# Two attention layers: the running maximum in two buffers with one fold, denominators in the low banks, and work moved across the stage boundaries

## The edit

- The running maximum has two buffers instead of three. The first two key tiles' SBUF copies are joined by one maximum (`join_copies`) in the step of group 1; key tile 3 is compared with the copy of key tile 2. At the block's end there is one fold instead of two.
- GpSimd's shift of group 4 waits for the join of the block two ahead.
- The split of group 3's shift gives DVE 304 of the 384 queries instead of 208.
- The transposed denominators go to banks 0 to 2 instead of 3 to 5 and the spread ones to banks 0 to 2 instead of 0, 2 and 4, and what comes before them waits for the copy of the second key tile, not the third. Where no block follows, banks 4 and 5 are used.
- The next stage's output projection of the first chunk is computed in the last blocks of the attention stage (`first_out_tiles`), in banks 0 to 3.
- The embedding table, built by DVE and GpSimd at the start of the second QKV stage, is gone: the row part is added on the way out of PSUM and the column part in a second DVE operation.
- The input loads are halved, and the loads of the query and key weights are split in two.

```
-SHIFT_DVE = 208
+XH = 2
+SHIFT_DVE = [208, 208, 208, 304, 208, 208]
+OUT_AHEAD = {(0, 2): (0,), (0, 3): (1,), (2, 2): (2,), (2, 3): (3,)}
+JOIN_BEHIND = 4
...
-    if j == 0:
-        dve.wait_ge(gn["x_in"][n], 16)
+    if j % (JB // XH) == 0:
+        dve.wait_ge(gn["x_in"][n][j * XH // JB], 16)
...
-            if out_proj:
-                pe.wait_ge(w_in[out_proj["w_at"]], 16)
-                out_tiles(0, 0)
-            pe.wait_ge(w_in[qkv["w_at"]], 16)
...
+                        if is_block(i, 0) and m % CT == 0:
+                            pe.wait_ge(w_in[qkv["w_at"][m // CT]], 16)
...
-        @block.gpsimd
-        def _(pool):
-            if emb:
-                pool.wait_ge(emb_copied, 1)
-                for m in range(1, MT, 2):
-                    add_embedding(nc.gpsimd, m).then_inc(emb_pool, 1)
...
+            def add_cols(i, m):
+                half, mt = divmod(m, CT)
+                dve.wait_ge(qk_read, MT * i + m + 1)
+                nc.vector.tensor_tensor(image(qk[half][:, mt, :]), image(qk[half][:, mt, :]), emb_cols(m), ALU.add)\
+                    .then_inc(qk_out, 1)
...
-                            nc.vector.tensor_tensor(qk[half][:, mt, :], qk_bank(m), emb_of(i, m), ALU.add)\
-                                .then_inc(qk_out, 1)
+                            nc.vector.tensor_tensor(image(qk[half][:, mt, :]), image(qk_bank(m)), emb_rows(i, m),
+                                                    ALU.add).then_inc(qk_read, 1)
+                            if m > 0:
+                                add_cols(i, m - 1)
+                            if m == MT - 1:
+                                add_cols(i, m)
...
+        def turned_den(t):
+            if live(t + 3):
+                return psum[:, 0:3, CH:512]
+            return psum[:, 4, 0:CH].rearrange("p (r x) -> p r x", r=3)
+
+        def spread_part(t, r):
+            return psum[:, r, CH:512] if live(t + 3) else psum[:, 5, r * P:(r + 1) * P]
...
+            def first_out_tiles(tiles):
+                pe.wait_ge(ahead["w_in"], 16)
+                pe.wait_ge(ahead["att_in"], 16)
+                for m in tiles:
+                    w = [ahead["w"][:, c, m * P:(m + 1) * P] for c in range(CT)]
+                    out_projection(nc, psum[:, m, 0:CH], w, ahead["att"]).then_inc(ahead["out_mm"], 1)
+
             def body(t, par):
                 for c in range(KC):
                     spare_free(t, c)
                     if c == BROADCAST_AT and not before(t, 1) and live(t - 1):
                         broadcast_max(t - 1, c)
                     if c == DEN_TURN_AT and not before(t, 3) and live(t - 3):
-                        bank_free(t, c, 2)
+                        bank_free(t, c, 1)
                         turn_den(t - 3)
                     if c == DEN_SPREAD_AT and not before(t, 3) and live(t - 3):
-                        bank_free(t, c, 2)
+                        bank_free(t, c, 1)
                         spread_den(t - 3)
...
                     if live(tv):
                         weigh(tv, pv, cv)
+                    if not live(t) and (t - NB, c) in OUT_AHEAD:
+                        bank_free(t, c, 2)
+                        first_out_tiles(OUT_AHEAD[t - NB, c])
+                    if live(tv):
                         add_keys(tv, pv, cv)
...
                     pool.wait_ge(dve_shifted, group(t, c))
-                    shift_part(nc.gpsimd, par, c, SHIFT_DVE, CH).then_inc(pool_shifted, 1)
+                    if c == JOIN_BEHIND and live(t + 2):
+                        pool.wait_ge(maxed, maxed_count(t + 2, 2))
+                    shift_part(nc.gpsimd, par, c, SHIFT_DVE[c], CH).then_inc(pool_shifted, 1)
...
             def maximum(t, par, s):
-                r = run[s % 3]
+                r = run[s % 2]
                 dve.wait_ge(scored, scored_count(slot(t, s)))
-                if s < 6:
-                    dve.wait_ge(copied, slot(t, s - 3))
-                    if not before(t, 1):
-                        dve.wait_ge(folded, 2 * t)
-                    other = prob[par][:, :, s - 3, :]
+                if s == 3:
+                    dve.wait_ge(copied, slot(t, 2))
+                    other = prob[par][:, :, 2, :]
                 else:
-                    dve.wait_ge(maxed, maxed_count(t, s - 3))
+                    dve.wait_ge(maxed, maxed_count(t, s - 2))
                     other = r[:, :, :]
...
+            def join_copies(t, par):
+                dve.wait_ge(copied, slot(t, 1))
+                if not before(t, 1):
+                    dve.wait_ge(folded, t)
+                nc.vector.tensor_tensor(run[0][:, :, :], prob[par][:, :, 0, :], prob[par][:, :, 1, :], ALU.max)\
+                    .then_inc(maxed, 1)
 
             def fold_slots(t):
...
                 nc.vector.tensor_tensor(fold[:, :, :], run[0][:, :, :], run[1][:, :, :], ALU.max).then_inc(folded, 1)
-                dve.wait_ge(folded, 2 * t + 1)
-                nc.vector.tensor_tensor(fold[:, :, :], fold[:, :, :], run[2][:, :, :], ALU.max).then_inc(folded, 1)
...
+                        if c == 1 and k == 0 and live(t):
+                            join_copies(t, par)
                         if c > 0 and live(t):
                             maximum(t, par, 3 * c + k)
```

More of the change, by code:

```diff
@@ L53, in norm_buffers @@
         gn[name + "_sem"] = ctx.enter_context(nc.semaphore(name))
-    gn["x_in"] = [ctx.enter_context(nc.semaphore(f"x_in{n}")) for n in range(N)]
+    gn["x_in"] = [[ctx.enter_context(nc.semaphore(f"x_in{n}_{h}")) for h in range(XH)] for n in range(N)]
     return gn
@@ L140, in load_x @@
                 b, c = divmod(n, CT)
-                sp.dma_start(gn["x"][:, c, b * HW:(b + 1) * HW],
-                             x_d[c * P:(c + 1) * P, b * HW:(b + 1) * HW]).then_inc(gn["x_in"][n], 16)
+                for h in range(XH):
+                    tokens = slice(b * HW + h * HW // XH, b * HW + (h + 1) * HW // XH)
+                    sp.dma_start(gn["x"][:, c, tokens], x_d[c * P:(c + 1) * P, tokens]).then_inc(gn["x_in"][n][h], 16)
             for n in range(CT):
@@ L196, in qkv_stage @@
         qk_out = sem("qk_out")
+        qk_read = sem("qk_read") if emb else qk_out
         v_done = sem("v_done")
@@ L223, in pairs_of_chunks, with image, emb_rows, emb_cols @@
             pair(NCH // 2 - 1, True)
[L225 to L229, removed]
+        def image(x):
+            return x.rearrange("p (h w) -> p h w", w=SIDE)
+        def emb_rows(i, m):
+            return bufs["emb_parts"][:, m, bass.ds(i % JB * (CH // SIDE), CH // SIDE)].unsqueeze(2)\
+                .broadcast_to([P, CH // SIDE, SIDE])
+        def emb_cols(m):
+            return bufs["emb_parts"][:, m, SIDE:2 * SIDE].unsqueeze(1).broadcast_to([P, CH // SIDE, SIDE])
         @block.sync
@@ L285, in out_tiles @@
                     out_projection(nc, out_bank(m), w, att[p]).then_inc(out_mm, 1)
+            if out_proj:
+                pe.wait_ge(w_in[out_proj["w_at"]], 16)
+                pe.sem_inc(out_mm, CT)
             if emb:
@@ L303, in pair @@
                     for m in range(MT):
+                        if is_block(i, 0) and m % CT == 0:
+                            pe.wait_ge(w_in[qkv["w_at"][m // CT]], 16)
                         if m >= 4:
-                            pe.wait_ge(qk_out, MT * i + m - 3)
+                            pe.wait_ge(qk_read, MT * i + m - 3)
                         elif m == 0 and not is_block(i, 0):
-                            pe.wait_ge(qk_out, MT * i)
+                            pe.wait_ge(qk_read, MT * i)
                         for c in range(CT):
@@ L375, in input_chunk @@
                     if out_proj:
-                        dve.wait_ge(out_mm, CT * i + c + 1)
-                        d = nc.vector.scalar_tensor_tensor(out=xc[p][:, c, :], in0=out_bank(c),
+                        if is_block(i, 0):
+                            dve.wait_ge(out_proj["early"]["out_mm"], c + 1)
+                        else:
+                            dve.wait_ge(out_mm, CT * i + c + 1)
+                        d = nc.vector.scalar_tensor_tensor(out=xc[p][:, c, :],
+                                                           in0=psum[:, c, 0:CH] if is_block(i, 0) else out_bank(c),
                                                            scalar=out_proj["bias"][:, c:c + 1], in1=res[p][:, c, :],
@@ L384, in input_chunk @@
                     d.then_inc(xc_ready, 1)
+            def add_cols(i, m):
[3 more added lines that the diff above has]
+                    .then_inc(qk_out, 1)
+            input_chunk(0, 0)
             if emb:
                 dve.wait_ge(emb_copied, 1)
[L388 to L393, removed]
             def pair(it, last):
@@ L400, in pair @@
                         if emb:
-                            if is_block(i, 0):
-                                dve.wait_ge((emb_dve, emb_pool)[m % 2], m // 2 + 1)
-                            elif mt == 0:
```

(66 more changed lines are left out.)

12 lines of the change are left out of this document (4 added, 8 removed).

## The program it belongs to

```
def _L0_conv_ref(x, gn_w, gn_b, qkv_w, qkv_b, proj_w, proj_b):   # x: (2, 512, 48, 48), fp32, 8 heads
    xn = _group_norm(x, gn_w, gn_b)                              # 32 groups
    y = jnp.einsum('oc,bchw->bohw', qkv_w, xn) + qkv_b[None, :, None, None]
    qkv = y.reshape(bx * HEADS, d, 3, n)                         # d = 64, n = 2304
    q, k, v = (qkv[:, :, 0, :], qkv[:, :, 1, :], qkv[:, :, 2, :])
    w_attn = jax.nn.softmax(jnp.einsum('ncq,nck->nqk', q, k * scale), axis=2)
    a = jnp.einsum('nqk,nck->ncq', w_attn, v).reshape(bx, cx, hx, wx)
    out = jnp.einsum('oc,bchw->bohw', proj_w, a) + proj_b[None, :, None, None]
    return out + x

def _L1_conv_ref(hidden_states, Wq, Wk, Wv, Wout, bout):
    emb = get_embeddings(...)          # 32 rows that depend on h only, 32 that depend on w only
    qk_hs = jnp.concatenate([hidden_states, emb], axis=1)
    q = qk_hs @ Wq; k = qk_hs @ Wk; v = v_hs @ Wv
    attn = jax.nn.softmax(jnp.einsum('bhqd,bhkd->bhqk', q, k) * scale, axis=-1)
    o = (attn @ v) @ Wout + bout
    return o + hidden_states

x = _L0_conv_ref(x, ...)
x = _L1_conv_ref(x, ...)
```

## Baseline

| | before |
|---|---|
| time, median of 3 | 4221.59 us |
| the profiled execution's own time, its span | 4219.53 us, 4217.8 us |
| mean granted TensorE clock | 0.993 |
| busy: PE / DVE / ACT / POOL | 4099.4 (97%) / 3278.0 (78%) / 2763.7 (66%) / 1773.6 (42%) us |
| output projection, PE L176, 384 matmuls (768 records) | 252.9 us busy |
| running maximum, DVE L856, 1440 | 1057.8 + 256.8 us busy |
| shift, DVE L589, 576; POOL L589, 564 | 972.1 us; 1752.6 us busy |
| pair of key tiles, DVE L870, 564 | 534.4 us busy |

### Profiler output for the unedited kernel

How to read it: one execution, slowest core, us unless ns; L and a number is a source line. 1 busy time by engine, 2 the same in 40 slices (tenths; PEclk the granted TensorE clock), 3 DMA queues, 4 the chain that set the end, 5 groups by cost and what they waited for, 6 DMA issues and landing times. The chain is left out here.

```text
span 4217.8 us, 88347 instructions
## 1 busy us (share of the span) xinstructions
PE 4099.4 (97%) x30024; PEld 1901.6 (45%) x30024; DVE 3278.0 (78%) x4032; ACT 2763.7 (66%) x3557; POOL 1773.6 (42%) x572
## 2 busy tenths in 40 slices
PE   7999999999999999998999989999999999999989
PEld 4554344444444444444555544444444444444445
DVE  3111999999999999997322239999999999999962
ACT  1112888888888888886000018888888888888840
POOL 0000455555555555553100005555555555555520
PEclk9999999999999999999999999999999999999999
DMA  4112000101000000011333220101000000000116
GB/s 176 75 75 94 10 27 19 37 13 32 20 28 22 22 23 26 26 49 51 118 102 127 97 95 9 31 20 32 19 28 24 22 22 26 24 21 30 42 47 215
DMA packets 157932, 208.41 MB, mean 49 GB/s; under 512 B 9008, under 2 KB 144304, under 8 KB 156848
## 3 DMA queue, kind: packets, MB, share of 16 engines
q1 hardware_dynamic: 137712, 179.28, 12.9%
q10 hardware_dynamic: 20160, 28.32, 1.8%
HBM read 113.19 MB, written 94.37 MB: 49 GB/s over the span
## 5 line engine op out<-in xcount | busy, mean ns | idle before, releaser
L589 POOL TENSOR_TENSOR prob<-prob,mx 128x1056 f32<-128x1056 f32 x564 | 1752.6, 3107 | 2237.0 <-DVE prob L589 2237.0
L753 ACT ACTIVATE prob<-psum_att 128x768 f32<-128x768 f32 x1728 | 1353.9, 822 | 938.6 <-PE psum_att L684 535.4
L684 PE MATMUL psum_att<-qst,kst 64*128 64x384 f32 x6912 | 1286.2, 504 | 30.3 <-DMA kst<-qk_scratch 17.8
L769 ACT ACTIVATE prob<-prob 128x1152 f32<-128x1152 f32 x1152 | 1292.9, 1175 | 16.5 <-POOL prob L589 14.5
L695 PE MATMUL psum_att<-prob,vst 128*32 128x384 f32 x13824 | 1239.3, 490 | 0.4 <-issue 0.4
L856 DVE TENSOR_TENSOR run<-psum_att,run 128x768 f32<-128x768 f32 x1152 | 1057.8, 947 | 24.3 <-PE psum_att L684 23.1
L589 DVE TENSOR_TENSOR prob<-prob,mx 128x1248 f32<-128x1248 f32 (+1 forms) x576 | 972.1, 1688 | 0.0
L684 PEld LDWEIGHTS psum_att<-qst,kst 64*128 64x128 f32 x6912 | 621.9, 187 | 575.2 <-issue 174.2
L695 PEld LDWEIGHTS psum_att<-prob,vst 128*32 128x32 f32 x13824 | 393.7, 109 | 718.4 <-issue 529.1
L870 DVE TENSOR_TENSOR two_tiles<-prob 128x768 f32<-128x768 f32 x564 | 534.4, 948 | 0.0
L309 PE MATMUL psum<-xc_l,wq 128*128 128x384 f32 x1536 | 504.0, 489 | 9.9 <-DVE qk_l L406 4.8
(11 more groups left out here) (56 smaller groups left out, 1690.9 us busy)
## 6 DMA issues: line engine op xcount, KB each, us to landing
qk_scratch<-qk_l SPq DMA_DIRECT2D x48, 768.0 KB, 3.5
v_scratch<-vo_l SPq DMA_DIRECT2D x24, 768.0 KB, 3.5
qst<-qk_scratch SPq DMA_DIRECT2D x96, 192.0 KB, 2.4
kst<-qk_scratch SPq DMA_DIRECT2D x96, 192.0 KB, 2.4
vst<-v_scratch SPq DMA_DIRECT2D x96, 192.0 KB, 2.5
att_scratch<-ob ACTq DMA_DIRECT2D x96, 192.0 KB, 1.9
attc_l<-att_scratch SPq DMA_DIRECT2D x24, 768.0 KB, 5.4
x_sb<-in_x SPq DMA_DIRECT2D x8, 1152.0 KB, 14.0
```

The lines of the kernel that those rows point to most:

```text
L589: return engine.tensor_tensor(x, x, m, ALU.subtract)
L684: mm = nc.tensor.matmul(psum[:, 2 * k + e, 0:CH], kst[rows, (3 * c + k) * P:(3 * c + k + 1) * P], qst[par][rows, :], start=True, stop=True ...
L753: nc.scalar.activation(prob[par][:, :, s, :], s_banks(k)[:, :, 0:CH], ACT.Copy).then_inc(copied, 1)
L769: nc.scalar.activation(x, x, ACT.Exp, scale=SCALE).then_inc(exp_done, 1)
```

## Measured

The kernel now needs 1.6% less time.

The kernel after takes 4153.85 us (median of 4 runs, 4153.11 to 4158.25) beside 4221.35 us for the kernel before (median of 4): a ratio of 0.9844, 95% interval 0.9828 to 0.9859, 67.5 us less. Its profiled execution spans 4151.3 us, 66.5 us less than before.

A forecast was written before the change was run, and what follows sets the result against it. It took DVE and PE, both nearly always busy in the attention stages, as limiting each block. From 4221.6 us it took 29 for the blocks and 21 for the seams: 4172 us, 8 times in 10 between 4140 and 4202.

The forecast's parts named there:

- 0.3 us a block, 29 us: Attention blocks: reductions about 0.3 us earlier release copies for the broadcast, low banks cut PE waits; 96 blocks gain 29 us.
- The term for the banks: Attention blocks: the low banks take away part of PE's two other waits; no size of its own, inside 0.3 us.
- That both engines limit a block: Attention block of 32.5 us: DVE has 0.75 us left and PE 0.45, so both limit it.
- The terms for DVE's waits on GpSimd: Group 3's split at 304: shift behind the reductions minus 1.27 us a block, DVE's own wider part plus 0.67.
- The plus of 0.45 us: Held-back GpSimd part behind the join: 3.11 us over three maxima of 2.67 delays the next shift, plus 0.45.
- a way to a slower kernel: Held-back GpSimd part costs DVE 1 us a block; blocks lose 0.5 to 0.8, about 4260 us; slower 0.05.
- The seams: 21 us forecast: Stage boundaries and start: moved output projections, second QKV stage's start and split input loads together save 21 us.
- 8 us were put for each of the two output projections: Two seams: a first chunk's output projection, 10.5 us of matmuls, moves into drain gaps; about 8 us each.
- 3 net for the start of the second QKV stage: Second QKV stage's start: 6 us gained from its idle time, partly the embedding table, less 3 for weights needed earlier.
- The split input loads: Kernel start: splitting the input loads gives 2 us.

## Looking back

### Why the prediction was right, and which of its terms were not

**What made the kernel faster.** The main cause is the single fold at a block's end. It lets DVE's reductions of the maximum come earlier, they release ACT's copies of the scores, and PE's broadcast of the maximum hardly stalls for them any more. With the running maximum of before put back (three buffers, two folds, the old split) the kernel took 4192.6 us, 38.7 more than the 4153.9 of the kernel after. The reductions then came 3.65 us after the block's first scores, against 3.26, and PE took 1.23 us from the broadcast to the next scores, against 0.85. The low banks for the denominators give 13 to 16 us: with them undone alone the kernel took 4169.6 us, 15.8 more, and PE came 0.16 us late at the spread in each block; undone on top of the old maximum they cost 12.6. The changes at the seams, the boundaries between stages, took the kernel before from 4219.7 to 4205.2 us when made alone, 14.6 us.

**The forecast was 4172 us, range 4140 to 4202; measured 4153.85.** It said that the gain in the blocks comes from reductions about 0.3 us earlier, which release the copies for the broadcast, and from the low banks. That is the mechanism. By the traces, from a block's first scores to its reductions it is 3.64 us before and 3.26 after: 0.38 earlier. The size was off: 0.3 us a block, 29 us, were put for both together by choice and not by a sum, and it is 0.52 us a block, 50.1 us, of which the fold has 0.40 and the banks 0.13 to 0.16. The blocks gave 21 us more than forecast and the seams 5 us less, so that the total missed by 18. The term for the banks was folded into the first without a size. It could be read in the kernel before: from the scores to the spread PE took 5.01 us (1021.23 to 1026.24), where a step that nothing holds up takes 4.85. And the 0.21 us of idle time at the broadcast was less than the stall, which is the distance from the broadcast to the next scores, 1.21 us, less the 0.80 that six matmuls need (so with the old split in the kernel after): 0.41, of which 0.05 are left. The page's idle time leaves out what falls behind matmuls that still count as busy.

**That both engines limit a block was half right.** PE sets the block: its six steps, one for each group of key tiles, of 4.85 us and 2.6 us of transposes and broadcasts make 31.7 us, and the blocks after are 31.67 and 31.57 us apart. DVE never was the limit by its sum. It had 0.74 us of idle time a block before (1436.22 of 1470 us busy, 32.18 us a block) and has 0.72 now. It limited by when one chain of its operations ends, from the last maximum through fold, shift and pair to the reductions. The prediction also took the block as 32.5 us, by counting instructions in a window; the folds are 32.18 us apart.

**The terms for DVE's waits on GpSimd were worth nothing.** The forecast took 1.27 us a block off the shift (the subtraction of the maximum) behind the reductions, which no longer waits for GpSimd, and added 0.67 for DVE's wider part in the shift ahead of them. Both happened (the first went from 2.72 to 1.48 us, the wider one takes 2.05 instead of 1.45), and neither shows in the time: with the split put back alone the kernel took 4153.7 us. GpSimd's smaller part takes 1.86 us, not 1.4, and still runs for 0.16 us when the shift begins. The terms changed a sum that did not limit. The step that would have told is where the operations stand: the wait for GpSimd lies behind the reductions and the 0.60 us ahead of them. With two folds that wider shift cost 49.8 us (4242.4 against 4192.6); without the second fold, 0.96 us, there is room for it.

**The plus of 0.45 us did not come.** GpSimd's shift of group 4, which now waits for DVE's join of the first two copies, was put at 3.11 us beside three maxima of 2.67, so that DVE's next shift would wait. Beside maxima it takes 2.46 us (1034.69 to 1037.15) and is done before that shift at 1037.30. 3.11 was its time beside the addition of a pair of key tiles, which reads both operands from SBUF and had begun 0.17 us earlier.

**There was a way to a slower kernel, but not where it was put.** The prediction saw it in the held-back GpSimd part, which would cost DVE more than forecast. It is the missing hold that costs: without GpSimd's wait for the join the kernel took 4280.3 us, slower than before, since the join (both operands in SBUF) is recorded with 3.19 us instead of 0.94 while GpSimd's part runs. The Trainium skill, "SBUF — State Buffer", section "SBUF: two separate sides", calls the port pair that VectorE and GpSimd share "an exclusive lock, not a bandwidth split", taken for the whole instruction by whichever of the two starts first, with a VectorE operation with two SBUF inputs among those that need it. The traces agree with it in both directions: DVE's join 3.19 against 0.94 us, GpSimd's part 3.11 against 2.46, and the maxima, with one operand in PSUM, stay at 0.95 us each beside it.

**The seams: 21 us forecast, 14.6 measured alone, 16.4 by the two traces.** 8 us were put for each of the two output projections moved into the attention stage and 3 net for the start of the second QKV stage, together 11 for the first seam; it gave 13.2, with a wait of 2.28 us for the weights (3 were put) and the 4.76 us wait for the embedding table gone. The last seam gave 3.5 instead of 8. Among the seams' terms this one missed by most. The first chunk's 10.5 us of matmuls had hidden the load of the second chunk's rows, which starts only with the stage; with them gone PE stands idle for 7.79 us there instead of 3.31. Nor did the moved matmuls fit into the gaps for nothing: from the end of the last sums over the keys to the last spread it is 5.5 us, where it was 2.4. 10.5 less 4.5 and 3.1 leaves 2.9 us, near the 3.5 measured. The split input loads were put at 2 us; the first QKV matmul comes 1.21 us earlier (24.27 against 25.48), but the first fold is at 427.2 us against 426.9, so nothing of it is left there. The changes at the seams were run only together; their shares are read from the two traces.

### What to carry to other kernels

When two engines are both about 98% busy, ask at which operation each one's waits end, and what stands ahead of it. Here a change of order that brought a releasing operation forward by 0.38 us in each of 96 blocks was worth 38.7 us, while 0.75 us taken off an operation behind it, with 0.60 us put ahead of it where the single fold had left room, did not show in the time. Read a stall of pipelined matmuls as the distance from one step's start to the next against the undisturbed step, not as recorded idle time. When work moves across a stage boundary, look at what it was hiding there: here a load that is issued with the stage had nothing left to run under.

### What the runs showed of the hardware that was not expected

- The duration of a GpSimd record depends on what DVE runs beside it: 1056 elements took 2.46 us beside maxima with a PSUM operand and 3.11 us where an SBUF addition of 0.95 us began just ahead of it. The wait for the other engine lies inside the record, on DVE too (a join of 0.94 us recorded with 3.19), and the row marks no wait; it shows as the difference between an operation's shortest and its other durations.
- A shift behind the reductions that took 0.78 us longer than alone (2.23 against 1.45) cost nothing that the time shows in 96 blocks, while 0.60 us ahead of them cost 49.8 us with two folds.
